# One more job of field picks on TensorE, four gathers fewer

## The diff under test

Block 2 gets an eighth field on TensorE, as block 3 has it: 30 jobs instead of 29 and 296 gathers instead of 300. The picks of field 7 go to `last_picks` for both blocks, and are folded by a product of their own, where before this was done for block 3's only. `square_picks`, `sum_picks` and `sum_pick_squares` cover 7 fields in every block. Block 2's layers lie in the new last job, 29, at later places (`LATE_AT`); blocks 0 and 1 stay in jobs 26 and 27. The gates for job j + 2 are still made in job j, job 29's so in job 27. The allowance for the gathers is 7 plus 1.2 for each half tile begun, or 1.9 in a job with layers, and it goes on through the last job.

```diff
-    PEF = [MMF - 1, MMF - 1, MMF - 1, MMF]
+    PEF = [MMF - 1, MMF - 1, MMF, MMF]
...
-    SUMMED = [PEF[b] - ((PEF[b] - 1, b) == JOBS[-1]) for b in range(BLOCKS)]
-    SUMMED_OF = [JOBS.index((SUMMED[b] - 1, b)) for b in range(BLOCKS)]
-    assert JOBS[-1][1] == BLOCKS - 1 and SUMMED_OF == sorted(SUMMED_OF) and SUMMED_OF[-1] == NJ - 2
+    SUMMED = MMF - 1
+    APART = [b for b in range(BLOCKS) if PEF[b] > SUMMED]
+    SUMMED_OF = [JOBS.index((SUMMED - 1, b)) for b in range(BLOCKS)]
+    assert APART == [BLOCKS - 2, BLOCKS - 1] and SUMMED_OF == [NJ - 6 + b for b in range(BLOCKS)]
...
-    TILE_AT = {2 * t + 2: t for t in range(12)}
-    TILE_AT[26], TILE_AT[27], TILE_AT[28] = 12, 13, 14
+    TILE_AT = {2 * t + 2: t for t in range(TILES - 2)}
+    TILE_AT[NJ - 1] = TILES - 2
...
-    HALVES = (0, 4)
-    AHEAD, GATHERS, STEPS = 8, 6, 5
-
-    def begun_until(n):
-        return min(max((n - AHEAD) * STEPS // GATHERS, 0), (NJ - 1) * TB * len(HALVES))
-
...
-    HIDDEN = {SUMMED_OF[m] + 2: m for m in range(BLOCKS - 1)}
+
+    LATE_AT = {(1, 3): TURN, (2, 3): L1A, (2, 6): L1B, (3, 3): L2, (3, 6): L3}
+    HIDDEN = {SUMMED_OF[m] + 2 + (m in APART): m for m in range(BLOCKS - 1)}
     assert len(HIDDEN) == BLOCKS - 1 and max(HIDDEN) == NJ - 1
+
+
+    HALVES = (0, 4)
+    AHEAD = 7
+    LET = [0] + list(itertools.accumulate(19 if j in HIDDEN else 12 for j in range(NJ) for _ in range(TB * len(HALVES))))
+    assert 10 * AHEAD + LET[-1] > 10 * sum(GF)
+
+    def begun_until(n):
+        return min(h for h in range(len(LET)) if 10 * AHEAD + LET[h] > 10 * n)
+
...
-    last_picks = sb("last_picks", [P, TB, V])
+    last_picks = sb("last_picks", [P, len(APART) * TB, V])
...
-                to = last_picks[:, 0:2, BOTH] if j == NJ - 1 else picks[:, t:t + 2, f, :]
+                to = picks[:, t:t + 2, f, :]
+                if f == SUMMED:
+                    to = last_picks[:, t - APART[0] * TB:t - APART[0] * TB + 2, BOTH]
...
             pick(NJ - 1, 0)
-            sum_pick_squares(BLOCKS - 1)
             dve.wait_ge(gathered[(LAST - 1) % RING], gathered_until(LAST - 1))
...
             def square_last(i0, i1):
-                act.wait_ge(pick_summed, PAIRS - 1 + max(i1 - 2, 0))
+
+                act.wait_ge(pick_summed, {TB: PAIRS - 2, TB + 2: PAIRS - 1, TB + 3: PAIRS, 2 * TB: PAIRS + 1}[i1])
...
+            square_last(0, TB)
             square_sums(BLOCKS - 2)
-            square_picks(BLOCKS - 1)
             relu1(BLOCKS - 2, 0)
-            square_last(0, 2)
+            square_last(TB, TB + 2)
             relu1(BLOCKS - 2, 1)
             square_tile(LAST - 1)
             relu2(BLOCKS - 2)
-            square_last(2, 3)
+            square_last(TB + 2, TB + 3)
             sigmoid(BLOCKS - 2)
             square_sums(BLOCKS - 1)
-            square_last(3, 4)
+            square_last(TB + 3, 2 * TB)
...
-                if m >= BLOCKS - 1:
-                    i = t % TB
-                    pe.wait_ge(last_squared, max(i, 1))
+                if t >= APART[0] * TB:
+                    i = t - APART[0] * TB
+                    pe.wait_ge(last_squared, 1 if i < TB else 1 + max(i - TB, 1))
                     nc.tensor.matmul(TOTAL[m][0:V, c], last_picks[:, i, :], ident[:, :], start=False, stop=False)
...
-                        if j in HIDDEN and (i, k) in AT:
-                            m, step = HIDDEN[j], AT[i, k]
+                        at = LATE_AT if j in HIDDEN and HIDDEN[j] in APART else AT
+                        if j in HIDDEN and (i, k) in at:
+                            m, step = HIDDEN[j], at[i, k]
```

More of the change, by code:

```diff
@@ L1 @@
+import itertools
 import concourse.bass as bass
@@ L387, in pick_last @@
                 dve.wait_ge(picked, p + 1 + k)
-                nc.vector.tensor_reduce(last_picks[:, i, BOTH], masked[p % 2][:, k, :].rearrange("p (s w) -> p w s", w=W),
+                nc.vector.tensor_reduce(last_picks[:, t - APART[0] * TB, BOTH], masked[p % 2][:, k, :].rearrange("p (s w) -> p w s", w=W),
                                         AX.X, ALU.add).then_inc(pick_summed, 1)
@@ L393, in sum_picks @@
                 dve.wait_ge(pick_summed, 2 * (SUMMED_OF[b] + 1))
-                nc.vector.tensor_reduce(pick_sums[:, c, BOTH], picks[:, c, 0:SUMMED[b], :].rearrange("p t f w -> p t w f"),
+                nc.vector.tensor_reduce(pick_sums[:, c, BOTH], picks[:, c, 0:SUMMED, :].rearrange("p t f w -> p t w f"),
                                         AX.X, ALU.add).then_inc(picks_reduced, 1)
@@ L399, in sum_pick_squares @@
                 nc.vector.tensor_reduce(pick_sums[:, b * TB:(b + 1) * TB, SQ],
-                                        pick_sq[:, :, 0:SUMMED[b], :].rearrange("p t f e -> p t e f"),
+                                        pick_sq[:, :, 0:SUMMED, :].rearrange("p t f e -> p t e f"),
                                         AX.X, ALU.add).then_inc(picks_reduced, 1)
@@ L546, in square_picks @@
                     act.wait_ge(picks_reduced, 2 * b)
-                nc.scalar.activation(pick_sq[:, :, 0:SUMMED[b], :], picks[:, b * TB:(b + 1) * TB, 0:SUMMED[b], 0:E],
+                nc.scalar.activation(pick_sq[:, :, 0:SUMMED, :], picks[:, b * TB:(b + 1) * TB, 0:SUMMED, 0:E],
                                      ACT.Square).then_inc(picks_squared, 1)
             def square_last(i0, i1):
-                act.wait_ge(pick_summed, PAIRS - 1 + max(i1 - 2, 0))
+                act.wait_ge(pick_summed, {TB: PAIRS - 2, TB + 2: PAIRS - 1, TB + 3: PAIRS, 2 * TB: PAIRS + 1}[i1])
                 nc.scalar.activation(last_picks[:, i0:i1, SQ], last_picks[:, i0:i1, SUM],
```

## The computation

```python
sp_emb = emb_tables[fidx, sp_input]              # 2048 x 26 x 32
lin_vals = lin_tables[fidx, sp_input, 0]
lin_output = ds_input @ lin_w.T + lin_b + jnp.sum(lin_vals, axis=1, keepdims=True)
s = jnp.sum(sp_emb, axis=1)
bi_pooled = 0.5 * (s * s - jnp.sum(sp_emb * sp_emb, axis=1))
x = jnp.concatenate([bi_pooled, ds_input], axis=1)
h = jax.nn.relu(x @ w1.T + b1)                   # 256
h = jax.nn.relu(h @ w2.T + b2)                   # 128
out = jax.nn.sigmoid(h @ fw.T + fb + lin_output)
```

## Baseline

| | |
|---|---|
| Median of three | 401.26 us |
| Profiled execution, its own time | 400.7 us |
| Its span | 398.9 us |
| TensorE matmul busy | 381.0 us (96%) |
| VectorE busy | 326.5 us (82%) |
| ScalarE busy | 215.0 us (54%) |
| GpSimd busy | 293.9 us (74%) |
| Indirect gathers | 300, 976 ns each |
| Mean granted clock of TensorE | 0.985 |

### One profiled run, no edit

How to read it: one execution, slowest core, us unless ns; L and a number is a source line. 1 busy time by engine, 2 the same in 40 slices (tenths; PEclk the granted TensorE clock), 3 DMA queues, 4 the chain that set the end, 5 groups by cost and what they waited for, 6 DMA issues and landing times.

```text
span 398.9 us, 5223 instructions
## 1 busy us (share of the span) xinstructions
PE 381.0 (96%) x1766; PEld 325.9 (82%) x1766; DVE 326.5 (82%) x312; ACT 215.0 (54%) x340; POOL 293.9 (74%) x310
## 2 busy tenths in 40 slices
PE   3999999999999999999999999999999969999885
PEld 2888888888888888888888888888888856767532
DVE  6799998989689796998969898798969993586942
ACT  5995846475563647646366754636565283222222
POOL 4777777777777777777777777777777777777770
PEclk9999999999999999999999999999999996999997
DMA  7732373234632263322733235223542222222220
GB/s 227 195 74 28 26 194 27 27 26 85 124 26 27 27 173 48 26 14 29 191 29 26 27 34 174 27 29 26 117 92 14 12 15 13 15 15 14 15 14 2
DMA packets 16899, 23.00 MB, mean 58 GB/s; under 512 B 6084, under 2 KB 15958, under 8 KB 15961
## 3 DMA queue, kind: packets, MB, share of 16 engines
q0 software_dynamic: 9600, 5.09, 23.1%
q1 hardware_dynamic: 7272, 17.58, 13.7%
HBM read 22.60 MB, written 0.04 MB: 57 GB/s over the span
## 4 chain that ended last, share of the span: by engine, by line
PE 92%; DVE 4%; ACT 2%; issue 1%; DMA 1%; ACTq 0%
PE cand L671 42%; PE cand L674 42%; PE bank_b L710 1%; PE bank_b L703 1%; PE bank_b L692 1%; PE bank_b L716 1%; PE cand L710 1%; PE bank_b L685 1%; PE bank_b L723 1%; DMA idx_raw<-sparse 1%; PE cand L703 1%; DVE sums L407 1%; ACT gates L533 1%; DVE last_picks L371 0%; DVE pick_sums L394 0%
## 5 line engine op out<-in xcount | busy, mean ns | idle before, releaser
L293 POOL DMA_INDIRECT rows<-table,row_idx x300 | 292.8, 976 | 94.2 <-issue 75.9
L671 PE MATMUL cand<-high,gates 128*128 128x462 f32 x812 | 308.6, 380 | 0.4 <-DVE gates L344 0.4
L674 PE MATMUL cand<-low,gates 128*128 128x462 f32 x812 | 304.7, 375 | 0.0
L671 PEld LDWEIGHTS cand<-high,gates 128*128 128x128 f32 x812 | 154.5, 190 | 23.2 <-issue 5.0
L674 PEld LDWEIGHTS cand<-low,gates 128*128 128x128 f32 x812 | 154.2, 190 | 20.4 <-issue 2.4
L371 DVE TENSOR_REDUCE picks<-masked 128x66 f32<-128x924 f32 x56 | 107.2, 1913 | 1.9
L365 DVE TENSOR_TENSOR masked<-cand,mask 128x924 f32<-128x924 f32 x57 | 63.7, 1117 | 45.9 <-PE cand L674 45.7
L519 ACT CAST bank_a<-codes 128x512 f32<-128x512 f16 x28 | 16.5, 591 | 118.5 <-DVE gates L344 118.5
L533 ACT ACTIVATE gates<-distance,one 128x512 fp32r<-128x512 bf16 x116 | 77.0, 711 | 0.0
L525 ACT ACTIVATE distance<-codes,minus_key 128x512 bf16<-128x512 f16 x112 | 74.3, 712 | 0.0
L344 DVE TENSOR_SCALAR gates<-bank_a,key_of 128x512 fp32r<-128x512 f32 x87 | 59.7, 737 | 0.5 <-ACT bank_a L519 0.5
(11 more groups left out here) (89 smaller groups left out, 90.0 us busy)
## 6 DMA issues: line engine op xcount, KB each, us to landing
stage<-tabs SPq DMA_DIRECT2D x7, 1617.0 KB
rows<-table,row_idx POOLq DMA_INDIRECT x300, 3.2
codes<-codes_dram SPq DMA_DIRECT2D x28, 128.0 KB, 3.0
stage<-tabs SPq DMA_DIRECT2D x7, 231.0 KB, 4.5
idx_raw<-sparse SPq DMA_DIRECT2D x1, 208.0 KB, 2.6
w_sb<-w2t SPq DMA_DIRECT2D x1, 128.0 KB
xT<-dense_rows SPq DMA_DIRECT2D x1, 120.0 KB
w_sb<-w1x SPq DMA_DIRECT2D x1, 80.0 KB
```

Source lines behind the costliest of these rows:

```text
L293: pool.indirect_dma_start(out=rows[t % RING][:, g * W:(g + 1) * W], out_offset=None, in_=table[:, :], in_offset=bass.IndirectOffsetOnAxis( ...
L671: first = nc.tensor.matmul(to, gate, high[f % 2][:, k, :], start=(k == 0), stop=False)
L674: last = nc.tensor.matmul(to, gate, low[f % 2][:, k, :], start=False, stop=(k == CHUNKS - 1))
```

## Measured

The kernel now needs 3.9% more time.

The changed kernel takes 416.45 us (median of 8, 416.29 to 418.25) against 401.18 us before (median of 8, 399.98 to 402.07): slower by 15.3 us, a ratio of 1.0389 (95% interval 1.037 to 1.0409). The forecast was 418.5 us, between 412.5 and 420.5.

The account below looks back on a forecast made before the run. The prediction took TensorE to bound the kernel: 401.3 + 11.8 (one more job) + 6.5 (second wait and slow clock) - 0.6 = 419.0 us. It forecast 418.5 us, between 412.5 and 420.5.

Parts of the forecast that it names:

- The job: On TensorE's path: four gathers become one more job of 56 matmuls, 0.21 us apart, adding 11.8 us.
- The gathers: Last gather starts about 5.0 us sooner, but the last tile's squares begin only at 389.88 us: at most some tenths gained.
- TensorE alone as the bound: Whole kernel: TensorE works through 29 jobs of field picks almost without a gap and bounds the time, not the gathers.
- The second wait: Job 27: gates and pick squares precede block 1's relu, so TensorE waits and slows as in job 26: +6.5 us.
- the fall of the clock: After job 27's wait, granted clock 0.50 as in job 26; without it the second term is about 3.3 us, 415.8 in all.
- The sum: Whole kernel: 401.3 + 11.8 + 6.5 - 0.6 = 419.0 us; forecast given as 418.5 us.

## Looking back

### Why the prediction was nearly right

The main cause of the 15.3 us is that the change puts one more job of 56 matmuls on TensorE, which was busy to 96% and reached its end no sooner than the gathers did, in exchange for four gathers that were not worth anything by themselves. With ScalarE's first relu moved ahead in jobs 26 and 27, and so without its long waits for it, the changed kernel took 408.91 us; the kernel before, freed of its own wait in the same way and of eight gathers, took 396.93 us. The difference, 12.0 us give or take 2, is the job. The other 3.3 us are a second wait of TensorE for such a relu.

**The job, forecast at 56 x 0.21 = 11.8 us: right.** It measured 12.0 us, give or take 2, between those two kernels. In the traces, the stretch from block 1's layers to the fold after the last job grew by 11.1 us, from 21.0 to 32.2 us. It grew by less than a job although four fold products of 0.22 us were added, since one wait ahead of layer 2, for the second relu of block 2, is in the kernel before alone:

```profile
PE bank_b L710 <- ACT h L578: 1.2, 1, 1.2
```

**The gathers, forecast to bring some tenths at most: right.** The last gather started at 383.02 instead of 387.92 us, and the end came 17.3 us later all the same. With the four gathers left out and no job in their place, the kernel took 401.01 us against 401.27 us. The reason that the forecast gave was looser than it seemed. It held the last gather against squares that start at 389.88 us, but these are of 15 other fields of the last tile. The squares of the last three fields start at 391.54 us, and the last gather's rows are there at about 391.2 us, an estimate from its start at 387.92 us and 3.28 us to landing.

**TensorE alone as the bound: true of the change, too simple for the kernel before.** With the first relu of block 0 moved ahead in the kernel before, TensorE came 4.2 us sooner to the next block's fold, and the time stayed at 401.93 us, because VectorE then waited up to 7.0 us for rows. With eight gathers left out as well it fell to 396.93 us. So two ends lay within about a microsecond of each other. An added cost on TensorE still counts in full, a saving there doesn't; the forecast needed only the first half.

**The second wait: foreseen, but sized at 6.5 us where it cost 3.4 us.** This is the step that failed. The mechanism is as described: with 30 jobs, ScalarE makes job 29's gates and a block's pick squares in job 27 ahead of block 1's relu, and TensorE waited 3.31 us there and then ran at a lower clock. With that relu alone moved ahead, the changed kernel took 413.07 instead of 416.45 us. The wait was forecast at its right length; the fall of the clock behind it, some 3.2 of the 6.5 us, is what the medians do not show. The 6.5 us were the difference of two jobs' lengths in one profiled execution, 25.5 and 19.0 us, and that difference is no steady price, for two reasons.

One is that a job with gates is longer anyhow. With the first relu moved ahead in the kernel before, job 26 still took 20.80 us from its fold to the next one (319.51 to 340.31 us) against 18.93 us for job 27, partly by new waits of up to 1.3 us ahead of layer 2.

The other is that the clock was granted differently from execution to execution. In the profile of before, after the wait in job 26, it was low from 328.8 to 335.6 us; in the profile after, in the same job, from 329.5 to 332.9 us, which is why that piece came out 1.5 us shorter with no change to it. In the profiled executions the second wait did cost about what was forecast: from job 27's fold to the end of block 1's layers the changed kernel took 22.13 us, 18.93 us with its waits filled by 14 matmuls each whose results nobody uses (so the clock's part is 3.2 us), and 16.37 us with the relu ahead. But over a whole execution, the median of the mean granted clock was 0.984 in the timed executions of the changed kernel and 0.984 with the second wait removed. So the 3.4 us that went with the wait are hardly more than its own 3.31 us. With the waits so filled, both falls of the clock together were worth 2.2 us by the medians and 3.9 us by the ratios, and part of what they gave was lost again to a longer fall behind the last job (a granted clock of 0.72 over 20.0 us against 0.78 over 18.5 us). Where in the timed executions the clock was low stays open, as only the profiled ones have a trace.

The Trainium skill, TensorE: Matmul & The Clock Gate, section "Part 1: The HAM clock gate", says that the array's clock has a full and a half rate, that activity releases the half rate, and that the watch over it is not tied to the kernel, so that the point of the change varies between executions. The traces agree on the two rates and on the varying point: granted clocks of 0.50 and 1.00 in windows of one microsecond after the first wait, and slow stretches of 6.8 and 3.4 us around the end of waits of 3.06 and 3.17 us. No run here shows the reason for the variation.

**The sum.** 11.8 + 6.5 - 0.6 = 17.7 us was added, and 15.3 us came. The profiled execution, at 17.3 us, looks like a confirmation of the 6.5 us (block 1's stretch in it grew by 6.7 us), but it lies 1.5 us above the median of its own kernel, at a mean granted clock of 0.978 against 0.984. How the 3.3 us beside the job divide between clock and waits in the median execution stays open to about a microsecond: the medians of one kernel differ by up to 0.9 us between groups of runs.

### What to carry to other kernels

Price a load shift by the engine that receives it, on the chain that ends last, and check what the engine that gives it away would be worth alone: here 12 us were paid for four gathers that brought nothing. When removing a wait brings nothing, look for a second end right behind the first (here 0.3 us) and take both away in one run. A wait seen in one profiled execution should be priced by its own length, not by comparing two stages that differ in other work, and the slow stretch behind it by several executions: here it was 3.4 us long once and 6.9 us long another time, and a slow stretch taken away in one place was partly made up for by a longer one at the end.

### What the runs showed of the hardware

- Around the end of a TensorE wait of 3.06 to 3.31 us the granted clock fell each time to 0.50 (1.2 GHz of 2.4) and stayed there for 3.4, 6.8 and 6.9 us; matmuls with 462 columns then started 0.39 us apart instead of 0.21 us. The same standstill filled with 14 matmuls whose results nobody uses left the clock at 1.00 in these jobs, and the kernel was 2.2 us faster (414.28 against 416.45 us), although the work waited as long. With waits of up to 1.3 us in place of the long ones, in jobs 26 and 27, the clock stayed at 1.00 from 330 to 360 us.
- The clock fell as well behind the last job, where TensorE was busy for only 11 to 14 us of the last 18 to 20 us. The granted clock there was 0.85 (kernel before), 0.78 (changed kernel) and 0.72 (waits filled). The mean granted clock goes with the time of one and the same program: with the waits filled, 411.31 us at 0.997 and 415.05 us at 0.986; with the first relu ahead in job 27, 411.91 us at 0.991 and 413.69 us at 0.982.
- GpSimd's indirect gathers, 128 rows of 33 values each, mostly start 1.25 us apart (0.95 us busy, 0.30 us between); in the kernel before, 26 of the 299 distances were longer, up to 2.24 us, and in another execution one gather at 30 us held GpSimd for 3.25 us. One took 3.28 us from its start to the instruction that used its rows. The Trainium skill, DMA: Bandwidth & Descriptors, section "Anatomy of one DMA — SWDGE (gpsimd) path", puts a fixed cost of about 2.0 us on such a transfer, most of it for completion; here the page of the profile has a median of 3.2 us from issue to landing, so the measured figure is the one to plan with.
